# Another order of work on all five engines in a fused tokenizer, attention and expert kernel

### What does this kernel compute?

```python
h = tokenizer(x)                      # 32 images, 64 patches each: two noisy linears, Mish gate, W3, position
h = concatenate([h, txt], axis=1)     # 32 x 192 tokens of 128 features
h = h + attention(layernorm(h))       # 8 heads of 16, softmax, W_o, residual, layernorm with gamma and beta
def experts(x):                       # on layernorm(h); 6144 tokens, top 2 of 8 experts
    gate_vals, idx = top_k(x @ router_w, 2); gates = softmax(gate_vals)
    for e in range(8):
        y = layernorm(x + relu(x @ w1[e] + b1[e]) @ w2[e] + b2[e], gamma[e], beta[e])
        out += sum(where(idx == e, gates, 0)) * y
    return out
h = h + experts(layernorm(h))
```

### What was edited?

The written-out calls of SyncE, ScalarE, TensorE, VectorE and GpSimd stand in another order, with GEN_ORDER to match (WIDE_ORDER is only wrapped anew). The arithmetic of each call is the same. `spin` calls with 98 products in 40 calls become 29 products in 9 calls. More expert tiles are written out in the mixed lists (TensorE 0 to 14 for 0 to 9), and the gate computation of VectorE stands in the list instead of in the loop. `mean_free`, which centres the output projection's weights, stands at reduce_max(2, 3) instead of reduce_max(5, 1), and the first use of the weights now waits for it. The diff, cut: of the lists the parts below.

```diff
 GEN_ORDER = """
-    tok:0 tok:1 w3:0 tok:2 w3:1 tok:3 xtr:0 tok:4 w3:2 w3:3 w3:4 xtr:1 tok:5 v:0 xtr:2 w3:5 v:1 xtr:3 tok:6 xtr:4 v:2
+    tok:0 tok:1 w3:0 tok:2 w3:1 tok:3 xtr:0 tok:4 w3:2 w3:3 w3:4 tok:5 xtr:1 v:0 xtr:2 v:1 w3:5 tok:6 xtr:3 v:2 xtr:4
...
@@ sync
-            ldx(0); load_weights_a(); ldx(1); ldx(2); ldt(0); ldx(3); ldt(1); ldx(4); ldx(5); ldx(6); ldt(2); ldt(3)
+            load_weights_a(); ldx(0); ldx(1); ldt(0); ldx(2); ldx(3); norm_rows(0); ldt(1); ldx(4); ldt(2); ldt(3)
...
@@ scalar
-            keys(0)
-            keys(1)
...
-            gexp(0); gexp(1); gexp(2); biases(); keys(2); keys(3); gexp(3); xnorm(0); xt(0); gexp(4); xnorm(1); hi(0)
+            keys(0); keys(1); gexp(0); keys(2); gexp(1); gexp(2); biases(); keys(3); xnorm(0); gexp(3); xt(0); gexp(4)
...
-            for t in range(9, GRID):
+            for t in range(15, GRID):
                 step_b(t + 1, t)
@@ tensor
             def project(p):
+                if p == 0:
+                    pe.wait_ge(dve_prep, 10)
                 pe.wait_ge(a_cT, p + 1)
...
-            tokens(0); tokens(1); turn_biases(); embed(0); tokens(2); embed(1); tokens(3); spin(4, 'w3', 1); turn_x(0)
-            tokens(4); key_query(0); embed(2); spin(1, 'w3', 2); take_high(0); embed(3); embed(4); turn_x(1); tokens(5)
...
-            spin(3, 'av1', 11); maxima(14, 0); take_high(15); project(11); spin(5, 'av1', 11); maxima(14, 1)
-            spin(1, 'av1', 11); score(12, 2); spin(4, 'o', 11); maxima(14, 2); spin(4, 'o', 11); count(8); score(12, 3)
...
-            weigh(15, 1); turn_c(14); turn_context(15); project(14); turn_c(15); step_b(0, -1, -2); step_b(-1, 0, -1)
-            turn_x2(13); project(15); step_b(1, -1, 0); route(13); step_b(2, 1, -1); step_b(3, 2, 1); step_b(4, 3, 2)
...
+            spin(5); tokens(0); tokens(1); turn_biases(); spin(5); embed(0); tokens(2); spin(5); embed(1); tokens(3)
+            turn_x(0); tokens(4); key_query(0); embed(2); embed(3); take_high(0); spin(3); embed(4); tokens(5)
...
+            maxima(5, 5); project(2); score(4, 1); tokens(11); turn_max(5); score(4, 2); embed(10); turn_context(3)
...
+            weigh(15, 1); turn_context(15); project(14); step_b(0, -1, -2); turn_c(15); step_b(-1, 0, -1); turn_x2(12)
+            project(15); step_b(1, -1, 0); step_b(2, 1, -1); route(12); step_b(3, 2, 1); step_b(4, 3, 2)
...
-            for t in range(10, GRID + 1):
+            for t in range(15, GRID + 1):
                 step_b(t + 1, t, t - 1)
@@ vector
-            ranks(15); step_b(10, 9); plan_counts(); select(15); step_b(11, 10); step_b(12, 11); plan_starts()
-            step_b(13, 12); plan_experts(); slots(15); plan_rows(); step_b(14, 13); plan_odd(); plan_picks()
-            step_b(15, 14); plan_halves()
+            select(15); plan_counts(); step_b(15, 14); slots(15); step_b(16, 15); gates(); step_b(17, 16)
+            plan_starts(); step_b(18, 17); plan_experts(); step_b(19, 18); step_b(20, 19); plan_rows(); plan_odd()
+            plan_picks(); step_b(21, 20); plan_halves()
...
@@ gpsimd
-            residual(3); scale1(10); scale2(4); shifted(10); residual(4); scale3(3); shifted(11); send(0, 0); send(0, 1)
-            scale3(4); send(0, 2); scale1(11); send(1, 0); send(1, 1); scale2(5); send(1, 2); residual(5); send(2, 0)
...
+            shifted(11); scale1(11); residual(3); tokid(3); scale2(4); send(0, 0); send(0, 1); send(0, 2); residual(4)
+            tokid(4); scale3(3); send(1, 0); send(1, 1); scale1(12); scale3(4); shifted(12); tokid(5); scale2(5)
...
```

More of the change, by code:

```diff
@@ L729, in _ @@
[L729 to L753, removed]
@@ new lines, in _ @@
+            hi(0); lo(0); xnorm(1); gexp(5); xt(1); xnorm(2); vcopy(0); hi(1); xt(2); lo(1); gexp(6); xnorm(3)
+            vcopy(1); hi(2); xt(3); lo(2); xnorm(4); vcopy(2); hi(3); xt(4); lo(3); vcopy(3); gexp(7); xnorm(5); hi(4)
+            xt(5); lo(4); mxt(0); hi(5); lo(5); soft(0, 0); xnorm(6); soft(0, 1); mxt(1); soft(0, 2); gexp(8)
+            soft(0, 3); soft(0, 4); soft(0, 5); xt(6); hi(6); context(0, 0); lo(6); context(0, 1); soft(1, 0); gexp(9)
+            soft(1, 1); vcopy(4); soft(1, 2); xnorm(7); soft(1, 3); mxt(2); context(1, 0); soft(1, 4); soft(1, 5)
@@ new lines, in _ @@
+            ct(0); soft(2, 0); mxt(3); soft(2, 1); context(1, 1); soft(2, 2); soft(2, 3); soft(2, 4); vcopy(5)
+            soft(2, 5); context(2, 0); xnorm(8); soft(3, 0); ct(1); soft(3, 1); xt(7); soft(3, 2); mxt(4); soft(3, 3)
+            context(2, 1); soft(3, 4); gexp(10); soft(3, 5); soft(4, 0); ct(2); context(3, 0); payload(0); hi(7)
+            lo(7); context(3, 1); soft(4, 1); gexp(11); soft(4, 2); mxt(5); soft(4, 3); xnorm(9); soft(4, 4); ct(3)
+            soft(4, 5); x2t(0); vcopy(6); soft(5, 0); context(4, 0); xt(8); soft(5, 1); payload(1); soft(5, 2)
@@ new lines, in _ @@
+            context(4, 1); soft(5, 3); vcopy(7); soft(5, 4); xnorm(10); soft(5, 5); xt(9); context(5, 0); ct(4)
+            x2t(1); hi(8); lo(8); payload(2); hi(9); mxt(6); xt(10); vcopy(8); lo(9); soft(6, 0); context(5, 1)
+            gexp(12); soft(6, 1); x2t(2); xnorm(11); hi(10); lo(10); soft(6, 2); mxt(7); soft(6, 3); payload(3)
+            soft(6, 4); ct(5); soft(6, 5); vcopy(9); soft(7, 0); context(6, 0); xt(11); soft(7, 1); payload(4)
+            soft(7, 2); x2t(3); soft(7, 3); mxt(8); context(6, 1); x2t(4); hi(11); lo(11); ct(6); soft(7, 4)
@@ new lines, in _ @@
+            vcopy(10); soft(7, 5); context(7, 0); soft(8, 0); xnorm(12); gexp(13); soft(8, 1); context(7, 1)
+            soft(8, 2); mxt(9); soft(8, 3); payload(5); soft(8, 4); ct(7); context(8, 0); soft(8, 5); xt(12)
+            soft(9, 0); context(8, 1); hi(12); lo(12); soft(9, 1); ct(8); x2t(5); soft(9, 2); mxt(10); soft(9, 3)
+            soft(9, 4); payload(6); gexp(14); soft(9, 5); soft(10, 0); context(9, 0); soft(10, 1); xnorm(13)
+            vcopy(11); soft(10, 2); context(9, 1); x2t(6); soft(10, 3); vcopy(12); xt(13); soft(10, 4); payload(7)
@@ new lines, in _ @@
+            mxt(11); ct(9); hi(13); lo(13); gexp(15); soft(10, 5); xnorm(14); context(10, 0); x2t(7); soft(11, 0)
+            xt(14); context(10, 1); soft(11, 1); soft(11, 2); soft(11, 3); payload(8); ct(10); hi(14); lo(14); x2t(8)
+            context(11, 0); soft(11, 4); mxt(12); soft(11, 5); xnorm(15); payload(9); context(11, 1); soft(12, 0)
+            xt(15); soft(12, 1); x2t(9); vcopy(13); hi(15); ct(11); lo(15); soft(12, 2); mxt(13); soft(12, 3)
+            context(12, 0); soft(12, 4); payload(10); soft(12, 5); vcopy(14); x2t(10); soft(13, 0); vcopy(15)
@@ new lines, in _ @@
+            soft(13, 1); context(12, 1); soft(13, 2); mxt(14); payload(11); soft(13, 3); context(13, 0); soft(13, 4)
+            x2t(11); soft(13, 5); soft(14, 0); context(13, 1); soft(14, 1); soft(14, 2); soft(14, 3); mxt(15)
+            soft(14, 4); ct(12); soft(14, 5); context(14, 0); ct(13); soft(15, 0); soft(15, 1); context(14, 1)
+            soft(15, 2); soft(15, 3); context(15, 0); soft(15, 4); ct(14); soft(15, 5); context(15, 1)
+            first_norm_row(); step_b(0, -1); ct(15); payload(12); step_b(-1, 0); step_b(1, -1); x2t(12); step_b(2, 1)
@@ L759, in weighted @@
+            step_b(3, 2); payload(13); step_b(4, 3); step_b(5, 4); step_b(6, 5); payload(14); step_b(7, 6); x2t(13)
+            payload(15); x2t(14); step_b(8, 7); step_b(9, 8); step_b(10, 9); step_b(11, 10); x2t(15); step_b(12, 11)
+            step_b(13, 12); step_b(14, 13); step_b(15, 14); gate_exps()
             def weighted(q):
@@ new lines, in _ @@
+            turn_x(1); value(0); key_query(1); turn_x(2); value(1); embed(5); take_high(1); tokens(6); key_query(2)
+            maxima(0, 0); spin(2); turn_x(3); maxima(0, 1); take_high(2); value(2); maxima(0, 2); spin(3)
+            maxima(0, 3); key_query(3); maxima(0, 4); turn_x(4); embed(6); take_high(3); maxima(0, 5); value(3)
+            tokens(7); maxima(1, 0); key_query(4); maxima(1, 1); turn_x(5); turn_max(0); maxima(1, 2); take_high(4)
+            maxima(1, 3); key_query(5); maxima(1, 4); take_high(5); maxima(1, 5); spin(2); score(0, 0); maxima(2, 0)
@@ new lines, in _ @@
+            turn_max(1); score(0, 1); maxima(2, 1); embed(7); turn_x(6); maxima(2, 2); score(0, 2); tokens(8)
+            score(0, 3); maxima(2, 3); value(4); score(0, 4); maxima(2, 4); score(0, 5); weigh(0, 0); maxima(2, 5)
+            key_query(6); maxima(3, 0); tokens(9); take_high(6); maxima(3, 1); weigh(0, 1); score(1, 0); maxima(3, 2)
+            embed(8); score(1, 1); maxima(3, 3); score(1, 2); maxima(3, 4); turn_max(2); score(1, 3); turn_context(0)
+            weigh(1, 0); maxima(3, 5); score(1, 4); embed(9); turn_c(0); maxima(4, 0); score(1, 5); turn_max(3)
@@ new lines, in _ @@
+            project(4); count(0); take_high(8); route(1); turn_max(6); maxima(7, 1); key_query(9); maxima(7, 2)
+            turn_x(10); value(8); maxima(7, 3); weigh(5, 1); maxima(7, 4); take_high(9); count(1); turn_x2(2)
```

(112 more changed lines are left out.)

196 lines of the change are left out of this document (39 added, 157 removed).

### What did one profiled run look like?

One profiled execution on the slowest core, in us unless ns is written; L12 is line 12 of the kernel. 1 busy time (PEld: TensorE's weight loads), 2 busy tenths in 40 slices (PEclk: granted clock), 3 DMA queues, 4 the chain that ended last, 5 costly groups with the idle time before them and its releaser, 6 DMA issues.

```text
span 520.7 us, 15481 instructions
## 1 busy us (share of the span) xinstructions
PE 477.7 (92%) x4636; PEld 377.0 (72%) x4636; DVE 419.1 (80%) x1711; ACT 363.0 (70%) x834; POOL 307.1 (59%) x447
## 2 busy tenths in 40 slices
PE   3779899999999999999989899999998999999975
PEld 3656556666666576667666799999998999999732
DVE  5887877999997898878755679899986888888765
ACT  5466557878776868675866587875776777877572
POOL 2352102534677887888787585777777775554520
PEclk9999999999999999999999999999999999999989
DMA  5255842413395242465213756787966988886598
GB/s 147 82 163 174 242 145 68 112 47 69 93 286 182 81 126 89 136 180 149 81 48 126 211 176 180 216 219 223 269 198 198 287 256 247 248 235 179 185 332 257
DMA packets 73396, 90.41 MB, mean 174 GB/s; under 512 B 9070, under 2 KB 57106, under 8 KB 73314
## 3 DMA queue, kind: packets, MB, share of 16 engines
q1 hardware_dynamic: 52466, 66.43, 45.1%
q0 software_dynamic: 6416, 12.93, 7.0%
q10 hardware_dynamic: 14432, 10.06, 6.3%
HBM read 63.25 MB, written 30.79 MB: 181 GB/s over the span
## 4 chain that ended last, share of the span: by engine, by line
PE 50%; POOL 16%; issue 14%; DVE 7%; DMA 5%; ACT 3%; SPq 3%; ACTq 1%; POOLq 0%; DVEq 0%
PE sbk L996 15%; POOL sorted_d L1727 9%; PE avb L1008 8%; PE mbk L1008 7%; DMA stk<-expert_d 3%; PE sbk L838 2%; PE mbk L871 2%; PE gen L819 2%; PE mbk L986 2%; DVE mx L1217 2%; PE sbk L898 2%; POOL rs L1713 1%; POOL kept L1704 1%; PE avb L913 1%; DMA xins<-in_xp 1%
## 5 line engine op out<-in xcount | busy, mean ns | idle before, releaser
L1727 POOL DMA_INDIRECT sorted_d<-pay,slot x96 | 95.6, 996 | 32.3 <-issue 26.1
L1217 DVE TENSOR_REDUCE mx<-mbk 128x4 f32<-128x768 f32 x96 | 91.2, 950 | 24.6 <-PE mbk L871 23.7
L659 ACT ACTIVATE pexs<-sbk 128x768 f32<-128x768 f32 x96 | 77.6, 809 | 28.2 <-PE sbk L898 26.4
L1741 POOL DMA_INDIRECT expert_d<-pexs,dest x70 | 69.9, 999 | 35.4 <-issue 17.0
L996 PE MATMUL sbk<-pexs 128*128 128x256 f32 (+1 forms) x224 | 50.5, 368 | 0.0
L707 ACT ACTIVATE pexs<-sbk,xins 128x256 f32<-128x256 f32 (+1 forms) x112 | 44.3, 462 | 8.8 <-PE sbk L996 5.4
L707 ACT ACTIVATE pexs<-sbk,w12s 128x256 f32<-128x256 f32 (+1 forms) x112 | 42.7, 450 | 9.9 <-PE sbk L996 9.1
L996 PE MATMUL sbk<-pexs,stk 128*128 128x256 f32 (+1 forms) x224 | 48.1, 358 | 0.5 <-issue 0.5
L1741 POOL DMA_INDIRECT expert_d<-xT,dest x33 | 33.0, 1001 | 17.5 <-DVE xT L1520 8.9
L996 PEld LDWEIGHTS sbk<-pexs 128*128 128x128 f32 x224 | 39.0, 190 | 3.9
L996 PEld LDWEIGHTS sbk<-pexs,stk 128*128 128x128 f32 x224 | 37.5, 191 | 4.3 <-issue 0.9
(11 more groups left out here) (278 smaller groups left out, 1254.5 us busy)
## 6 DMA issues: line engine op xcount, KB each, us to landing
stk<-pack_d SPq DMA_DIRECT2D x28, 512.0 KB
pexs<-pack_d SPq DMA_DIRECT2D x28, 512.0 KB, 4.8
stack_d<-kqs ACTq DMA_DIRECT2D x48, 192.0 KB
stk<-stack_d SPq DMA_DIRECT2D x64, 144.0 KB
xn<-sorted_d SPq DMA_DIRECT2D x47, 132.0 KB
pack_d<-in_w SPq DMA_DIRECT2D x16, 256.0 KB
xins<-in_xp SPq DMA_DIRECT2D x16, 128.0 KB, 3.4
hs<-in_txt SPq DMA_DIRECT2D x16, 128.0 KB, 2.6
```

The source lines that it names most:

```text
L659: act.activation(pex[p % 2][m][:, :, :], sbk[:, :, 0:COLS], ACT.Exp, scale=0.25).then_inc(a_pex, 1)
L1217: dve.tensor_reduce(dst, mbk[:, :, 0:COLS].rearrange("p h (c s) -> p h c s", c=2), AX.X, ALU.max).then_inc(d_mx, 1)
L1727: pool.indirect_dma_start(sorted_d[:, :], bass.IndirectOffsetOnAxis(ap=slot[p % 6][:, 2 * k + w:2 * k + w + 1], axis=0), pay[p % 6][:, k, ...
L1741: pool.indirect_dma_start(expert_d[:, :], bass.IndirectOffsetOnAxis(ap=dest[fin % DESTS][:, k:k + 1], axis=0), ye[fin % RESULTS][:, k, :], ...
```

### How fast was the old version?

| what | value |
|---|---|
| median of 3 runs | 521.08 us (520.38 to 524.92) |
| profiled execution's own time, its span | 522.49 us, 520.7 us |
| busy PE / PE weight load / DVE / ACT / POOL | 477.7 / 377.0 / 419.1 / 363.0 / 307.1 us |
| chain that ended last, by engine | PE 50%, POOL 16%, issue 14%, DVE 7%, DMA 5% |
| chain by line, largest | PE sbk L996 15%, POOL sorted_d L1727 9%, PE avb L1008 8%, PE mbk L1008 7% |
| granted TensorE clock, mean | 0.994 |

### Did it help?

Change in run time: -1.2%.

The kernel after takes 515.03 us (median of 13 runs, 511.68 to 518.25) where the kernel before takes 521.19 us (13 runs, 520.12 to 524.92). The ratio is 0.9882 with a 95% interval of 0.9863 to 0.9901: faster by 1.2%. The ratios leave out executions that took over 1.5% more than the fastest one of their kernel. The profiled execution took 514.19 us with a span of 512.5 us, against 522.49 us and 520.7 us.

The account below looks back on a forecast made before the run. The prediction took the order of work to set the time from about 45 to 290 us, with waits through GpSimd from 155, and TensorE to bound the expert stage; -3 - 7 + 2 = -8 us gave 513 us, 503 to 522.

Parts of the forecast that it names:

- the products behind the first scatter are slack, and the interleaving shortens the waits: Routing stretch, 155 to 290 us: GpSimd carries the chain, not TensorE; better interleaving removes 7 us of waits.
- the 52 products removed there: Unread TensorE products behind the first routing count, among 69 removed (22 us); their removal is no gain in full.
- GpSimd's 21 us of waits for VectorE: Between scatters, GpSimd waits 10.7 + 7.3 + 3.0 us for payload rows; a third, 7 us, was to go.
- the 7: Scatter stretch: 7 us saved by interleaving, a third of GpSimd's 21 us of waits on VectorE.
- The 3 us ahead of the first scatter: Start of the kernel: 17 fewer products before the first scatter bring it forward by some 3 us.
- The 2 us given back in the expert stage: Expert stage, bound by TensorE: one pair more of routing moves into it and costs some 2 us.
- the forecast's -8 us: Whole kernel: the sum -3 - 7 + 2 = -8 us.
- The centring of the projection's weights: Centring of the output projection's weights and its wait: ahead of their use, they cost nothing.
- The way to the other side: Attention, 230 us: removed filler leaves idle time, the clock falls, 6% lost, 535 us; slower by over 1% 0.13.

### Why was the prediction right in its number and wrong in a step?

The forecast was 513 us, between 503 and 522 us, and faster by over 1% as the likeliest case; the kernel took 515.03 us, 1.2% faster.

**The main cause.** The gain belongs to two parts of the change together: the 69 unread products that left TensorE, and an order in which the freed time is used. Neither part gained anything by itself; which of the four engines' new lists the gain needs wasn't tried.

| | 98 products | 29 products |
|---|---|---|
| old order | 521.19 us | 525.33 us (ratio 1.0055, 1.0024 to 1.0087) |
| new order | without waits of their own 525.98 us (ratio 1.0064, 1.0036 to 1.0091), with waits 528.15 us (1.0132, 1.0074 to 1.0190) | 515.03 us (ratio 0.9882, 0.9863 to 0.9901) |

In the new order TensorE paces the way to the first expert tile: with the products back as mere work, inside the calls and without a wait of their own, the first scatter moves from 136.8 to 144.4 us, the stretch to the first load of expert rows from 139.5 to 145.1 us, and the time rises by 9.5 us (1.8% by the ratios); the chain that ended last is then 67% TensorE and 0% GpSimd. In the old order the same work taken out brings the first scatter 1.5 us earlier and shortens the stretch by 2.0 us; TensorE's idle time grows by 13.7 us, as much as its busy time falls (13.6 us), and the granted clock falls with it.

**The step that failed: the products behind the first scatter are slack, and the interleaving shortens the waits.** The prediction put the 52 products removed there off the path, as the chain of waits ran through GpSimd, and gave 7 us to the interleaving as a third of GpSimd's 21 us of waits for VectorE. In the old order the products were nearly slack: some 17 us of them taken out shortened the stretch by 2.0 us, though at a lower clock. In the new order they were not. The stretch from the first scatter to the first load of expert rows did shorten by 5.8 us, close to the 7. But the new order with the products back needed 145.1 us for it, like the kernel before (145.3 us): GpSimd's 21.0 us of waits fell to 13.7 us there, but its waits for slots rose from 1.0 to 9.2 us. The interleaving shortened the stretch only once the products were gone. The chain before named GpSimd, but VectorE, for which GpSimd waited, itself waited for TensorE: 10.5 us for the products whose maxima it takes, between 140 and 290 us, 7.1 us in the kernel after and 15.0 us with the products back.

**The 3 us ahead of the first scatter** were mis-sized: 6.1 us in the trace. 17 fewer products are 5.5 us at 0.32 us each, so the start came earlier by all of that work and a little more, where the prediction counted half of it. In the old order the same 17 fewer brought 1.5 us.

**The 2 us given back in the expert stage** came, from another place. The tiles themselves took 195.2 us against 195.1 us although a pair of routing more stands among them. 2.1 us were lost between the first load and the first product, where TensorE waits 2.4 us for the last normalized context, and 1.5 us behind the last tile. The sum of the trace, -8.2 us, is the forecast's -8 us partly by luck, as the terms missed in both directions: -6.1 us for -3, -5.8 us for -7 and +3.7 us for +2. The medians show -6.2 us.

**The centring of the projection's weights** was priced at nothing. No wait for it shows in the trace; it wasn't tried alone.

**The way to the other side**, idle time and a falling clock, did happen, in part. The mean granted clock went from 0.994 to 0.980 in the profiled executions. Over the 13 executions of the kernel after it lay between 0.972 and 0.983, and a line through them has 3.8 us for each 0.01 of mean clock; lines through two sets of executions of the kernel before have 1.7 and 2.3 us. An estimate from these lines puts the 0.014 at some 2 to 5 us given back. In the old order without the products there was idle time, a lower clock and no gain: the nine executions that the ratio counts had clocks of 0.962 to 0.977 and took 521.83 to 526.30 us. That the clock decided there is argued from this, as no run held it fixed. In the kernel after, TensorE was busy for 2.49 us from 55 to 60 us and ran the next 5 us at 0.51 of full speed, nearly all at the lower of the clock's two levels (1.2 of 2.4 GHz), and with 13 products in that gap both stretches had a clock of 1.00. The Trainium skill, page "TensorE: Matmul & The Clock Gate", Part 1, says that the default state is throttled and that activity releases the throttle. The trace agrees as far as the low clock behind idle time goes; a throttled state at the start it doesn't show, as the granted clock is 1.00 from 0 to 15 us, with TensorE busy for 6.98 us of them.

**The transfer list** plays no measurable part: with it alone put back the ratio was 0.9883, against 0.9882.

### What carries over to other kernels?

Filler work on TensorE does two things at once, it takes time and it keeps the granted clock up, and a new order changes what each of them costs; try the filler and the order each alone, since here each alone was slower and both together were faster. A chain that runs through a later engine doesn't make the earlier one slack: add known work to the suspect, without a wait of its own, and see what comes back and whether the chain moves to it. When filler is taken out, look for gaps behind which the granted clock falls, and try to fill those alone; here 13 products in one such gap brought its clock back to 1.00, and the kernel took 513.31 us for 515.03, a gain not clear of the noise.

### What did the runs show of the hardware that was not expected?

The granted clock differs between executions of one kernel, and the time goes with it. In the old order without the 69 products, the three executions with mean clocks of 0.976 and 0.977 took 521.83 to 522.56 us, and the three at 0.962 to 0.967 took 525.86 to 526.30 us. In the kernel before, at clocks of 0.983 to 0.993, the first 19 executions beside the experiments ranged over 5.2 us (518.79 to 523.96), with less of a relation to the clock (1.7 us for each 0.01, against 2.9).

In the kernel after, TensorE was idle for 3.80 of the 10 us ahead of the 5 us at 0.51. With 13 products more there it was idle for 0.89 of the 10 us, and the next 5 us had a clock of 1.00.

Five packings of expert weights, two transfers of 256 KB each, moved to another place in one queue made the kernel slower by 1.4% by the ratios (1.0025 for 0.9882). In the profiled execution one score waited 3.4 us, with packings issued on both sides of its row of maxima, and the clock from 125 to 130 us was 0.54; these are not shown to be the whole cost. The same packings in the order of the kernel before cost nothing measurable.
